# A decoder layer on one core: the first batch's values and keys ahead of its x1, the first expert's slots loaded in the attention's block, the last two output tiles one by one

## What was changed

In period -1, the second values product and the keys product of batch 0 are put behind the first values product, ahead of the transposes of x1, the values going to the fourth score bank. The buffer `slots_first` is now allocated for the whole program (`prepare` uses its space for two of its own tiles); SP fills it at the end of the second block, once the scatters have landed, and the third block's load of the first expert's slots is gone. There ACT and DVE treat the first half of the first expert's weight pieces, then its slots, then the second half. For the last expert, the third and fourth output tiles have semaphores and a chain each, the fourth in another bank (`ps_t[0]`).

```diff
-        first_loaded = [keep.enter_context(nc.semaphore(name)) for name in ("wi_loaded0", "wo_loaded0")]
+        slots_first = keep.enter_context(nc.sbuf_tensor("slots_first", [P, ST, ROW], F32))
+        first_loaded = [keep.enter_context(nc.semaphore(name)) for name in ("wi_loaded0", "wo_loaded0", "slots_loaded0")]
...
+        spare = slots_first[:, :, :].rearrange("p t c -> p (t c)")
+        gv_bias = spare[:, 0:XF]
         gk_bias = sb("gk_bias", [P, PAIRS])
-        bv_rows = sb("bv_rows", [P, PAIRS, P])
+        bv_rows = spare[:, XF:2 * XF].rearrange("p (j q) -> p j q", j=PAIRS)
         gk_ps = [ctx.enter_context(nc.psum_tensor(f"gk_ps{i}", [P, 512], F32)) for i in range(OUTS)]
...
             periods(sp, period)
+            sp.wait_ge(scattered, 32 * B)
+            sp.dma_start(slots_first[:, :, :], slots_dram.rearrange("(e t p) c -> e p t c", t=ST, p=P)[0]
+                         ).then_inc(first_loaded[2], 16)
 
         @block.tensor
...
+                if front and attend and (j, k) in ((6, 2), (7, 1)):
                     pe.wait_ge(v_ready, value_at(n, {6: 0, 7: 2}[j]))
...
                     values(n, 0, fill(p, j, 2))
+                    if not attend:
+                        values(n, 2, fill(p, j, 3))
+                        keys(n, 0)
                     ps = fill(p, j, 1)
...
+                    if front and attend:
                         values(n, 2, fill(p, j, 1))
...
+                    if j >= PAIRS - 2 and front and (attend or j == PAIRS - 1):
                         keys(p + 1, j - PAIRS + 2)
...
+                    if front and not attend:
+                        values(n, 2, 3)
+                        keys(n, 0)
+                if j == 7 and front and attend:
                     values(n, 2, 1)
...
+        slots_in = [slots_first, sb("slots_in1", [P, ST, ROW])]
         wi = [split(f"wi{i}", [P, KC, I]) for i in range(2)]
...
                 sp.dma_start(slots_in[i][:, :, :], batch_of(slot_tiles, e)).then_inc(slots_loaded[i], 16)
-                if is_zero(g) and i == 0:
-                    return
                 sp.dma_start(wi_in[i][:, :, :], batch_of(io["wi"], e)).then_inc(wi_loaded[i], 16)
                 sp.dma_start(wo_in[i][:, :, :], batch_of(io["wo_e"], e)).then_inc(wo_loaded[i], 16)
 
-            load(0, 0)
             load(0, 1)
             with sp.Fori(1, E // 2) as g:
...
+                        ps = ps_t[0][:, 0:C] if last and u == 3 else ps_o[v][:, (u % 2) * C:(u % 2) * C + C]
                         for f in range(IT):
                             if u == 0:
                                 pe.wait_ge(hidden_split, IT * e + f + 1)
-                            mm = products(ps_o[v][:, (u % 2) * C:(u % 2) * C + C],
+                            mm = products(ps,
                                           [h[:, f, u * P:u * P + P] for h in hidden],
                                           [w[:, f, :] for w in wo[i]], f == 0, f == IT - 1)
-                    mm.then_inc(o_full, 1)
+                        if last and v == 1:
+                            mm.then_inc(last_full, 1)
+                    if not last or v == 0:
+                        mm.then_inc(o_full, 1)
 
             transposes(0, 0)
             all_experts(pe, expert)
...
 
-            for n in range(PIECES):
+            for n in range(PIECES // 2):
                 weight(0, 0, n)
             slots(0, 0)
+            for n in range(PIECES // 2, PIECES):
+                weight(0, 0, n)
             all_experts(act, expert)
 
         @block.vector
...
 
+            def last_outputs(i):
+
+                last_ps = (ps_o[1][:, 0:C], ps_t[0][:, 0:C])
+                for u in range(2):
+                    t = 2 + u
+                    dve.wait_ge(last_full, u + 1)
+                    dve.scalar_tensor_tensor(out=y[i][:, t, :], in0=last_ps[u],
+                                             scalar=slots_in[i][:, t, 2 * C:2 * C + 1], in1=slots_in[i][:, t, C:2 * C],
+                                             op0=ALU.mult, op1=ALU.add).then_inc(last_chain, 1)
+                    dve.wait_ge(last_chain, 3 * u + 1)
+                    dve.bn_stats(st[:, u, :], y[i][:, t, :]).then_inc(last_chain, 1)
+                    dve.wait_ge(last_chain, 3 * u + 2)
+                    dve.bn_aggr(m[:, 1, u, :], st[:, u, :]).then_inc(last_chain, 1)
+                    dve.wait_ge(last_chain, 3 * u + 3)
+                    dve.tensor_scalar(var[:, 1, u:u + 1], m[:, 1, u, 1:2], EPS_LN / 4, None, ALU.add
+                                      ).then_inc(last_var, 1)
+                for u in range(2):
+                    t = 2 + u
+                    dve.wait_ge(last_root, u + 1)
+                    dve.tensor_scalar(y[i][:, t, :], y[i][:, t, :], m[:, 1, u, 0:1], root[:, 1, u:u + 1],
+                                      ALU.subtract, ALU.mult).then_inc(last_ready, 1)
...
-                if last:
-                    norm(g, i, 1)
-
-            for n in range(PIECES):
+                if not last:
+                    outputs(g, i, 1)
+                else:
+                    last_outputs(i)
+
+            for n in range(PIECES // 2):
                 weight(0, 0, n)
             slots(0, 0)
+            for n in range(PIECES // 2, PIECES):
+                weight(0, 0, n)
             all_experts(dve, expert)
 
         @block.gpsimd
...
 
+            def last_scatter(i):
+                for u in range(2):
+                    pool.wait_ge(last_var, u + 1)
+                    pool.tensor_tensor(root[:, 1, u:u + 1], var[:, 1, u:u + 1], half_pow[:, 0:1], ALU.pow
+                                       ).then_inc(last_root, 1)
+                for u in range(2):
+                    t = 2 + u
+                    pool.wait_ge(last_ready, u + 1)
+                    stand(pool, g_stood)
+                    pool.indirect_dma_start(
+                        out=out_rows, out_offset=bass.IndirectOffsetOnAxis(ap=token[i][:, t:t + 1], axis=0),
+                        in_=y[i][:, t, :], in_offset=None, bounds_check=last_token, oob_is_err=False
+                    ).then_inc(out_stored[i], 16)
+
...
                 pool.wait_ge(token_ready, e + 1)
-                for v in range(2):
+                for v in range(1 if last else 2):
                     pool.wait_ge(var_done, 2 * e + v + 1)
                     pool.tensor_tensor(root[:, v, :], var[:, v, :], half_pow[:, 0:2], ALU.pow).then_inc(root_done, 1)
                     scatter(g, i, v)
+                if last:
+                    last_scatter(i)
 
             all_experts(pool, expert)
             for i in range(2):
...
```

More of the change, by code:

```diff
@@ L166, in decoder_kernel, with prepare @@
                 **{name: w.enter_context(nc.semaphore(name)) for name in names})
-            prepare(nc, io, consts, weights, inputs, gk_dram, gv_dram)
+            prepare(nc, io, consts, weights, inputs, slots_first, gk_dram, gv_dram)
             attention_and_router(nc, io, consts, weights, inputs, half_pow, slots_dram, gk_dram, gv_dram, wi_first, wo_first,
-                                 first_loaded)
-        experts(nc, io, consts, half_pow, slots_dram, wi_first, wo_first, first_loaded)
-def prepare(nc, io, consts, weights, inputs, gk_dram, gv_dram):
+                                 slots_first, first_loaded)
+        experts(nc, io, consts, half_pow, slots_dram, wi_first, wo_first, slots_first, first_loaded)
+def prepare(nc, io, consts, weights, inputs, slots_first, gk_dram, gv_dram):
     with ExitStack() as ctx:
@@ L196, in prepare @@
         v_bias = sb("v_bias", [P, 2, XF])
-        gv_bias = sb("gv_bias", [P, XF])
+        spare = slots_first[:, :, :].rearrange("p t c -> p (t c)")
+        gv_bias = spare[:, 0:XF]
         gk_bias = sb("gk_bias", [P, PAIRS])
-        bv_rows = sb("bv_rows", [P, PAIRS, P])
+        bv_rows = spare[:, XF:2 * XF].rearrange("p (j q) -> p j q", j=PAIRS)
         gk_ps = [ctx.enter_context(nc.psum_tensor(f"gk_ps{i}", [P, 512], F32)) for i in range(OUTS)]
@@ L444, in attention_and_router @@
 def attention_and_router(nc, io, consts, weights, inputs, half_pow, slots_dram, gk_dram, gv_dram, wi_first, wo_first,
-                         first_loaded):
+                         slots_first, first_loaded):
     with ExitStack() as ctx:
@@ L734, in clear @@
                     pe.wait_ge(v_ready, value_at(p, {0: 1, 4: 3}[j]))
-                if front and (j, k) in ((6, 2), (7, 1)):
+                if front and attend and (j, k) in ((6, 2), (7, 1)):
                     pe.wait_ge(v_ready, value_at(n, {6: 0, 7: 2}[j]))
@@ L901, in others @@
                         pe.matmul(ps[:, 0:TT * E], ones, seen[:, :, :], start=False, stop=True).then_inc(rank_full, 1)
-                    if front:
+                    if front and attend:
                         values(n, 2, fill(p, j, 1))
@@ L930, in period @@
                         keys(p, j + 2)
-                    if j >= PAIRS - 2 and front:
```

(22 more changed lines are left out.)

## The computation

```python
x = _layernorm(x + linear_attention(x))                      # x1
x = _layernorm(x + cross_attention(x, fside, ctx, mask))     # q from x1; k, v from fside and ctx
t = layer_norm(x)                                            # with gamma and beta
dispatch[top1, slot] += t * keep                             # rank within the expert, at most 512
h = gelu(einsum('ech,ehi->eci', dispatch, wi), approximate=False)
expert_out = einsum('eci,eih->ech', h, wo)
x = _layernorm(x + weight * expert_out[top1, slot])
```

## Baseline

| what | value |
|---|---|
| time, median of 3 runs (lowest, highest) | 2577.08 us (2575.4, 2577.11) |
| time of the profiled execution | 2576.09 us |
| span of the profiled execution | 2574.2 us |
| PE busy (matmul) | 2488.4 us, 97% |
| DVE, ACT, POOL busy | 66%, 64%, 57% |
| mean granted TensorE clock | 0.988 |

### One profiled run, no edit

The page is one execution under the profiler, slowest core; times in us unless marked ns, Lnnn a source line. Parts: engine busy times, 40 slices in busy tenths (PEclk is TensorE's granted clock), DMA queues, the critical chain, the costliest instruction groups (busy, mean ns, idle before and its releaser), DMA issues. The chain is left out here.

```text
span 2574.2 us, 65045 instructions
## 1 busy us (share of the span) xinstructions
PE 2488.4 (97%) x17808; PEld 1997.2 (78%) x17808; DVE 1698.3 (66%) x6293; ACT 1655.0 (64%) x4561; POOL 1468.7 (57%) x1446
## 2 busy tenths in 40 slices
PE   8979999999999999999999999999999999994998
PEld 6767777777877777778777777777878777773997
DVE  3336667676676766766666676677766767664775
ACT  3337666676666666666666666666666666663664
POOL 1225666666666666666666666666666666662122
PEclk9989999999999999999999999999999999997999
DMA  8624111111111111111111111111111111111342
GB/s 264 227 93 131 49 50 51 43 42 39 49 49 46 44 47 45 48 45 42 47 44 45 44 45 41 44 44 40 41 32 43 45 42 41 42 57 71 115 172 71
DMA packets 119967, 165.41 MB, mean 64 GB/s; under 512 B 55574, under 2 KB 69910, under 8 KB 117742
## 3 DMA queue, kind: packets, MB, share of 16 engines
q1 hardware_dynamic: 106350, 142.77, 18.6%
q0 software_dynamic: 6656, 11.93, 1.3%
q10 hardware_dynamic: 6912, 10.10, 1.1%
HBM read 115.83 MB, written 58.03 MB: 68 GB/s over the span
## 5 line engine op out<-in xcount | busy, mean ns | idle before, releaser
L1346 POOL TENSOR_SCALAR prob<-prob,inv_total 128x333 f32<-128x333 f32 x512 | 598.2, 1176 | 615.5 <-DVE inv_total L1086 615.5
L1080 DVE CUSTOM_DVE_ANT_0 masked<-score,mask_add 128x333 f32<-128x333 f32 x1024 | 476.1, 503 | 521.4 <-PE score L779 507.2
L964 ACT ACTIVATE prob<-masked,low 128x333 f32<-128x333 f32 x1024 | 576.4, 564 | 251.7 <-DVE low L1080 251.7
L971 ACT ACTIVATE prob_t<-prt 128x384 f32<-128x384 f32 x1024 | 474.3, 492 | 92.5 <-PE prt L803 89.9
L803 PE MATMUL prt<-consts,prob 128*128 128x128 f32 x3072 | 466.0, 274 | 6.5 <-POOL prob L1346 5.5
L817 PE MATMUL proj<-prob_t,v_s 128*64 128x256 f32 (+1 forms) x3072 | 388.6, 388 | 0.6 <-ACT prob_t L971 0.6
L803 PEld LDWEIGHTS prt<-consts,prob 128*128 128x128 f32 x3072 | 355.9, 141 | 27.6 <-issue 8.2
L779 PE MATMUL score<-k_s,q_s 64*128 64x333 f32 x2048 | 364.4, 468 | 0.0
L817 PEld LDWEIGHTS proj<-prob_t,v_s 128*64 128x64 f32 (+1 forms) x3072 | 198.0, 136 | 191.9 <-issue 117.2
L1320 POOL TENSOR_SCALAR mask_add<-mask_in 128x1024 bf16<-128x1024 uint8 x256 | 274.0, 1070 | 21.6
L1091 DVE TENSOR_SCALAR prob<-prob,inv_total 128x333 f32<-128x333 f32 x512 | 271.4, 530 | 18.2
(11 more groups left out here) (215 smaller groups left out, 5707.8 us busy)
## 6 DMA issues: line engine op xcount, KB each, us to landing
mask_in<-in_mask SPq DMA_DIRECT2D x128, 256.0 KB, 2.7
v_s<-gv_dram SPq DMA_DIRECT2D x64, 154.0 KB
k_s<-gk_dram SPq DMA_DIRECT2D x256, 38.5 KB, 1.8
gk_dram<-wi_first ACTq DMA_DIRECT2D x40, 231.0 KB, 4.1
slots_dram<-row SPq DMA_DIRECT2D x16, 514.0 KB, 6.7
slots_in<-slots_dram SPq DMA_DIRECT2D x8, 1028.0 KB, 5.6
gv_dram<-wo_first SPq DMA_DIRECT2D x16, 512.0 KB
x_t_in<-in_x_t SPq DMA_DIRECT2D x32, 256.0 KB, 2.6
```

The costliest lines, as they stand in the source:

```text
L964: act.activation(prob[:, m, 0:NK], masked[:, m, :], ACT.Exp, bias=low[:, c:c + 1], scale=-1.0, accum_out=total[:, c:c + 1]).then_inc(prob_ ...
L971: act.activation(prob_t[:, i, :, t * P:t * P + P], prt[m % 2][:, 0:PW].rearrange("p (k q) -> p k q", k=3), ACT.Copy).then_inc(prob_t_ready, 1)
L1080: dve.tensor_tensor_reduce(masked[:, m, :], score[m][:, 0:NK], mask_add[:, c % (4 * RING), :], -SCALE, 3e38, ALU.add, ALU.min, low[:, c:c ...
L1346: pool.tensor_scalar(prob[:, m, 0:NK], prob[:, m, 0:NK], inv_total[:, c:c + 1], None, ALU.mult).then_inc(pool_weighted, 1)
```

## On the chip

New time over old: 0.9967, so close to no change.

The changed kernel took 2568.0 us (median of 7 runs, 2566.39 to 2568.36), the kernel before, timed beside it, 2575.67 us (7 runs, 2574.62 to 2577.11). The ratio is 0.9967 with a 95% interval of 0.9956 to 0.9979, that is 5.4 to 11.3 us less; the medians differ by 7.67 us. The forecast was 2569.7 us; it stood on the earlier median of the kernel before, 2577.08 us over three runs. The profiled execution of the changed kernel took 2568.36 us with a span of 2566.6 us, 7.6 us shorter than that of before.

A forecast was written before the change was run, and what follows sets the result against it. PE was taken to carry the kernel, so stretches where it waits or has ended count in full: 2.7 + 3.7 + 1.0 = 7.4 us less, giving 2569.7 us, 8 times in 10 between 2567 and 2574.

The forecast's parts named there:

- the three steps: Three stretches where PE waits or has ended: 2.7 us at the first batch, 3.7 at the first expert, 1.0 at the end.
- First expert: Third block's opening: slots loaded early, half the weight pieces lead, first product begins near 2371.2 us instead of 2374.92; 3.7 us less.
- The half microsecond allowed for SP's issue ahead of the barrier: End of the second block: cost allowed for SP issuing the slots' load, already taken off in the 3.7 us.
- The feared way to the other side: Block's end waits for the slots' transfer, third block 1 us worse; with the first batch's lead also lost, about 2577.5 us.
- First batch: Period -1: queries follow x1's rest at once, 2.5 us less; 2.7 us in all with the clock staying up.
- may stay up: Period -1: PE idles more briefly before x1, so its clock may hold; this raises 2.5 us to 2.7 us.
- End: Last scatters: POOL, after earlier scatters, needs two powers of about 0.72 us each; scatter starts near 2566.25 instead of 2567.32, 1.0 us less.

## Afterwards

### Why the prediction was right, and where it was not

The time came out 1.7 us below the forecast, the largest of the three steps held, and one of the three failed. The main cause of the gain is that the first expert's slots are loaded ahead of the third block's opening and that half of the weight pieces now stand behind them: the first product begins 4.41 us after the opening instead of 8.75 us, and with this part alone the kernel took 2570.82 us instead of 2576.07 us (ratio 0.998, 0.9971 to 0.9989). Both halves are needed: with all weight pieces ahead of the slots again, the product began 6.82 us after the opening.

- **First expert: 3.7 us forecast, 3.84 us in the profile.** The mechanism held; the term was a little small. The half microsecond allowed for SP's issue ahead of the barrier was not paid: from the second scatter's issue to the opening it took 7.83 us in both kernels (2358.34 to 2366.17 us, after 2356.04 to 2363.87 us), and 7.83 to 7.85 us in every other profile. So the first product began 4.34 us sooner after the opening. In this pair of profiles half a microsecond of it is gone at the end of that product, whose 48 matmuls took 13.57 us instead of 13.08 us at a granted clock of 0.81 instead of 0.85. That is scatter and not the change's: with the first batch's part alone, which leaves this beginning as it was, they took 13.59 us at 0.81, and with the slots' part alone 13.16 us. From the opening to the second expert's transposes it took 21.83 to 22.31 us in the four profiles with the old beginning and 17.58 to 17.99 us in the three with the new one; the means differ by 4.3 us. The feared way to the other side, that the block's end would wait for the slots' transfer, cost nothing that can be seen: the opening kept its 7.83 us, and the transfer had landed half a microsecond ahead of it. The Trainium skill, "DMA: Bandwidth & Descriptors", section "Rules for kernel authors", advises to issue a transfer early, compute, and wait late, so that its fixed cost is hidden. The trace agrees: the 5.2 us from the load's issue to its landing now lie inside the 7.83 us that the change of blocks takes anyway.

- **First batch: 2.7 us forecast, 0.70 us in the profile. This is the step that failed.** The forecast took 2.5 us for queries that no longer stand behind the first keys and the second values, and added 0.2 us because the clock "may stay up". Of the two products only the values had stood between x1's rest and the queries; the keys had run before it was ready (169.96 to 171.58 us). The queries did follow x1's rest at once, and began 2.99 us sooner after the first batch's residual. But TensorE still waited for x1 and then for its rest (in the stretch of 4.0 us ahead of the queries, 165.1 to 169.1 us, it was busy for 0.63 us), the granted clock fell to its lower level, 1.2 GHz, and stayed there from the queries to the end of the scores, 6.4 us at a mean of 0.52. Before, such a low stretch of 4.9 us had been filled with the keys and values that the change took out of it. What was saved in waiting was given back in speed: from the queries' start to the scores it took 3.80 us instead of 2.33 us, and the scores took 2.50 us instead of 1.39 us. With that part alone the kernel took 2575.41 us against 2576.07 us (ratio 0.9998, 0.9988 to 1.0007). With 18 matmuls of no use put into the two waits of the changed kernel the clock stayed at 1.00, the first scores ended 11.42 us after the first batch's residual instead of 13.87 us, and the kernel took 2565.88 us against 2576.07 us of the kernel before. So the failed step is the clock that was taken to stay up. The Trainium skill, "TensorE: Matmul & The Clock Gate", section "HAM oscillation — how this bites in real kernels", describes this course: a wait for data lets the clock drop, and the next products start slow. The trace agrees, with the 0.52 granted behind the two waits.

- **End: 1.0 us forecast, 1.49 us in the profile; 16.08 us instead of 17.56 us with that part alone.** The mechanism held: GpSimd is tied up by the earlier scatters and then has two powers to take. The term was undersized because a power of one column was priced like one of two, 0.72 us each; the two took 1.10 us together, and the scatter followed 0.78 us after them.

- **What brought the time close to the forecast is in part luck.** Of the 1.7 us, 1.4 us are the kernel before itself: the forecast stood on its median of 2577.08 us, and timed beside the changed kernel it took 2575.67 us. The change's own stretches in the profile sum to 3.84 + 0.70 + 1.49 = 6.0 us, or 6.5 us with 4.3 us for the first expert, not 7.4 us. The measured difference of the medians, 7.67 us, has an interval of 5.4 to 11.3 us, which holds all of these. Timed alone, the three parts differed from the kernel before by 5.25, 0.66 and 1.64 us, 7.55 us in all, each with an uncertainty of more than 2 us. The profile's extra 2.11 us up to the first residual is not shown to be an effect of the change: the last two tiles' part alone, with the old preparation, also had its residual at 161.69 us, the changed preparation with the old order of the weight pieces at 163.63 us. Moving the buffers alone gave a ratio of 1.0002 (0.9993 to 1.0011), which leaves room for up to 1.8 us. The 0.51 us by which the lead shrank over the 32 periods lie within the scatter: from the first transposes of probabilities to the last batch's second residual the eight profiles took 2157.59 to 2158.63 us, in no order that follows the change.

### What to carry to other kernels

A block of a program that opens with a load should have that load issued ahead of the barrier, and what is needed only later should stand behind the work that it feeds: here the early load alone, with all the weight pieces still ahead of the slots, brought 1.93 of the 4.34 us by which the first product began sooner. Where TensorE's work is moved into a gap, look at what then runs behind the next gap and at which clock level: work that filled a slow stretch is replaced there by the work that was to come sooner. When a profile shows a gain, compare it at a point ahead of the first changed instruction, since a lead there can be one execution's and not the change's.

### What was not expected of the hardware

The preparation, up to the first batch's residual, ended between 161.58 and 164.04 us in eight profiles. In three of them the granted clock around 125 to 130 us was 1.00, and it ended by 162.16 us; in five it was 0.66 to 0.71, and it ended at 162.65 us or later. Kernels with and without the change's buffers stand in both groups. Ahead of this stretch lies the same wait of TensorE in all eight, 2.27 to 2.36 us for one transfer, and the twelve products behind it took 2.85 or 2.86 us in the three and 4.41 or 4.42 us in the five. So nearly the same wait lets the clock fall in one execution and not in another, which is worth 1.6 us here. Single times of the kernel before scatter by more: of the 22 runs that were timed with four of the experiments, the four with a mean granted clock of 0.989 took 2573.44 to 2574.52 us and the five with 0.987 took 2575.70 to 2577.74 us.

Eighteen matmuls that compute nothing of use, put into waits of TensorE, shortened the stretch from the residual to the end of the first scores by 2.45 us (13.87 to 11.42 us).
